# A 512-wide graph layer with its hidden features in partitions, and score rows spread by transfers

### What is the reference?

```python
# L2, per graph of 128 nodes: x [128, 256], adj [128, 128]
H = (adj != 0)
Dn = 1 / (H @ adj[0])                 # 0 where the sum is not positive
Be = 1 / H.sum(axis=0)
conv(x, W, b) = Dn[:, None] * (H @ (Be[:, None] * (H.T @ (x @ W.T)))) + b
h = relu(conv(x, W1, b1))             # [128, 512]
h = layer_norm(h) * gamma + beta      # over the 512 features
y = conv(h, W2, b2) + x
# L3: a score per edge
Xw = X @ Wv + bv;  sj = Xw @ aw[:256];  si = Xw @ aw[256:]
e = leaky_relu(sj[None, :] + si[:, None] + ab, 0.2)
T = A * exp(e);  T = T / T.sum(axis=-1, keepdims=True)
out = relu(sum over k = 0..2 of T^k X @ Wk[k] + bk[k])
```

### Which lines change?

W1 becomes the stationary side of the hidden product, so that its result has features in partitions and the nodes of both graphs in the columns; the turns go, and b1 becomes a column per partition. Dn no longer scales rows of the result: it goes through DRAM into a row on all partitions (`send_dn`, `fetch_dn`) and is multiplied into the mixer on GpSimd (`scale_mixer`). The mean comes from two more columns of 1/512 behind W2. The mean square comes from squares made on ScalarE, summed on VectorE, and two products per pair with two columns (`variance`). `project` becomes two tasks with a bank each. Score rows of pairs 0 to 5 go to DRAM and back to all partitions (`send_scores`, `fetch_scores`) in place of `spread_scores`. All written orders and placements are new, keep_warm stands after mixer:0 in both.

```diff
-        w2_hi, w2_lo = sb("w2_hi", [HC, F], F32R), sb("w2_lo", [HC, F], F32R)
+        w2_hi, w2_lo = sb("w2_hi", [HC, F + 2], F32R), sb("w2_lo", [HC, F + 2], F32R)
...
+            def send_dn(t):
+                sp.wait_ge(S["make_dn"], count("make_dn", t.group * GROUP + GROUP - 1))
+                pairs = slice(t.group * GROUP, (t.group + 1) * GROUP)
+                sp.dma_start(dn_scratch[t.group], flat(dn_col[:, pairs])).then_inc(dn_sent[t.group % DN_SLOTS], 16)
+            def fetch_dn(t):
+                sp.wait_ge(dn_sent[t.group % DN_SLOTS], 16 * (t.group // DN_SLOTS + 1))
+                free(sp, "dn_row", t)
+                sp.dma_start(as_row(of(dn_row, t)), dn_scratch[t.group].rearrange("n k -> (n k)").partition_broadcast(P))\
...
+            def send_scores(t):
+                sp.wait_ge(S["bias_scores"], t.done())
+                n = BY_ROWS.index(t.pair)
+                sp.dma_start(scores_scratch[t.pair], scores[:, t.pair, 1]).then_inc(scores_sent[n % SCORE_SLOTS], 16)
+            def fetch_scores(t):
+                n = BY_ROWS.index(t.pair)
+                sp.wait_ge(scores_sent[n % SCORE_SLOTS], 16 * (n // SCORE_SLOTS + 1))
+                free(sp, "score_row", t)
+                sp.dma_start(as_row(of(score_row, t)), scores_scratch[t.pair].rearrange("n b -> (n b)").partition_broadcast(P))\
...
+            def root_h(t):
+                pool.wait_ge(S["moments_h"], count("moments_h", t.pair))
+                mean, square = moments[:, N_H, t.pair, :, 0], moments[:, N_H, t.pair, :, 1]
+                variance = variance_eps[:, N_H, t.pair]
+                next_step(pool.tensor_tensor(mean_minus[:, N_H, t.pair], mean, mean, ALU.mult))
+                next_step(pool.tensor_tensor(variance, square, mean_minus[:, N_H, t.pair], ALU.subtract))
+                next_step(pool.tensor_scalar(variance, variance, 0.0, EPS_NORM, ALU.max, ALU.add))
+                pool.tensor_tensor(rstd[:, N_H, t.pair], variance, minus_half[:], ALU.pow).then_inc(S["root_h"], 1)
+            def scale_mixer(t):
+                pool.wait_ge(S["copy_mixer"], t.done())
+                pool.wait_ge(dn_fetched[t.group % DN_SLOTS], 16 * (t.group // DN_SLOTS + 1))
+                rows = of(dn_row, Turn(t.group * GROUP + GROUP - 1))[:, :, t.pair % GROUP].rearrange("p n b -> p b n")
+                pool.tensor_tensor(of(mixer, t), of(mixer, t), rows, ALU.mult).then_inc(S["scale_mixer"], 1)
...
             def mix(t):
                 bank = take(t, "mix")
                 pe.wait_ge(S["make_x2"], t.done())
-                pe.wait_ge(S["copy_mixer"], t.done())
+                pe.wait_ge(S["scale_mixer"], t.done())
...
-                    for c in range(FC):
-                        last = three(bank[:, :], (of(zT_hi, t)[:, c, b], of(zT_lo, t)[:, c, b]),
-                                     (w1_hi[:, c, :], w1_lo[:, c, :]), c == 0, c == FC - 1)
+                    for r in range(HC // 2):
+                        at = slice((half * (HC // 2) + r) * P, (half * (HC // 2) + r + 1) * P)
+                        for c in range(FC):
+                            last = three(halves(bank)[:, r], (w1_hi[:, c, at], w1_lo[:, c, at]),
+                                         (flat(of(zT_hi, t)[:, c]), flat(of(zT_lo, t)[:, c])), c == 0, c == FC - 1)
...
-                    for c in range(HC):
-                        last = pe.transpose(bank[:, c * P:(c + 1) * P], of(hidden, t)[:, b, c * P:(c + 1) * P], ident[:, :])
+            def variance_product(t):
+                bank = bank_of("project_b", t)[:, F + 2:F + 2 + 2 * PAIR]
+                pe.wait_ge(S["fold_squares"], t.done())
+                for b in range(PAIR):
+                    last = pe.matmul(bank[:, 2 * b:2 * b + 2], of(squares, t)[:, 0, b], mean_cols[:], start=True, stop=True)
+                last.then_inc(S["variance"], 1)
...
-                act.activation(flat(of(hidden, t)), flat(of(hidden, t)), ACT.Relu).then_inc(S["relu_hidden"], 1)
+            def square_a(t):
+                act.wait_ge(S["relu_h_a"], t.done())
+                free(act, "squares", t)
+                act.activation(as_row(of(squares, t)), bank_of("hidden_a", t)[:, :], ACT.Square).then_inc(S["square_a"], 1)
+            def square_b(t):
+                act.wait_ge(S["split_h_b"], count("split_h_b", t.pair))
+                act.activation(bank_of("hidden_b", t)[:, :], bank_of("hidden_b", t)[:, :], ACT.Square).then_inc(S["square_b"], 1)
...
+            def raise_hidden(half, task, source):
...
+                    for r in range(HC // 2):
+                        part, c = halves(bank_of(source, t))[:, r], half * (HC // 2) + r
+                        last = dve.tensor_scalar(part, part, b1_cols[:, c:c + 1], 0.0, ALU.add, ALU.max)
+                    last.then_inc(S[task], 1)
...
+            def sum_squares(t):
+                dve.wait_ge(S["square_a"], count("square_a", t.pair))
+                dve.wait_ge(S["square_b"], count("square_b", t.pair))
+                whole = as_row(of(squares, t))
+                dve.tensor_tensor(whole, bank_of("hidden_b", t)[:, :], whole, ALU.add).then_inc(S["sum_squares"], 1)
+            def fold_squares(t):
+                dve.wait_ge(S["sum_squares"], t.done())
+                dve.tensor_tensor(of(squares, t)[:, 0], of(squares, t)[:, 0], of(squares, t)[:, 1], ALU.add).then_inc(S["fold_squares"], 1)
+            def moments_h(t):
+                dve.wait_ge(S["variance"], t.done())
...
+                for b, source in enumerate(("project_a", "project_b")):
+                    dve.tensor_copy(moments[:, N_H, t.pair, b, 0:1], bank_of(source, t)[:, F:F + 1])
+                dve.tensor_copy(moments[:, N_H, t.pair, :, 1], bank_of("project_b", t)[:, F + 2:F + 2 + 2 * PAIR:2]).then_inc(S["moments_h"], 1)
...
-                for b in range(PAIR):
-                    last = dve.scalar_tensor_tensor(of(x3, t)[:, b], halves(bank_of("convolve", t))[:, b],
-                                                    dn_col[:, t.pair, b:b + 1], of(x2_twice, t)[:, b], ALU.mult, ALU.add)
-                last.then_inc(S["sum_x3"], 1)
+                dve.tensor_tensor(flat(of(x3, t)), bank_of("convolve", t)[:, :], flat(of(x2_twice, t)), ALU.add).then_inc(S["sum_x3"], 1)
```

More of the change, by code:

```diff
@@ L26 @@
 PE_ORDER = """
[L27 to L30, removed]
@@ new lines @@
+    neighbors:2@3 neighbors:3@4 mixer:1@6 mixer:2@7 aggregate:2@1 neighbors:4@2 mixer:3@3 aggregate:3@6 self:4@1 flip_x1:0@4
+    neighbors:5@5 aggregate:4@2 make_g:0@6 values:0@0 neighbors:6@4 mixer:4@5 keys:0@2 neighbors:7@1 flip_x1:1@6 self:5@7
+    mixer:5@3 weigh:0@5 aggregate:5@2 values:1@4 keys:1@6 flip_x1:2@5 flip_x1:3@3 mixer:6@1 weigh:1@2 aggregate:6@7
+    make_scores:0@6 values:2@2 keys:2@5 flip_x1:4@7 spread:1@1 mixer:7@3 self:6@6 self:7@1 weigh:2@3 flip_x1:5@5
+    gather_w:1@6 keys:3@7 make_bias:0@3 keys:4@6 weigh:3@0 values:3@4 weigh:4@7 aggregate:7@3 keys:5@6 spread:3@5
@@ new lines @@
+    make_mean:0@0 weigh:5@7 values:4@3 mix:0@1 mix:1@6 values:5@5 spread:5@0 gather_w:3@7 hidden_b:0@1 hidden_a:0@6
+    gather_w:5@7 flip_x1:6@0 hidden_a:1@2 flip_x1:7@4 hidden_b:1@7 keys:6@3 project_b:0@0 project_a:0@6 mix:2@1 variance:0
+    keys:7@2 weigh:6@4 hidden_a:2@7 mix:3@3 project_b:1@1 weigh:7@5 variance:1 hidden_b:2@4 spread:7@2 project_a:1@0
+    convolve:0@6 values:6@3 gather_w:7@5 hidden_b:3@2 mix:4@6 project_a:2@7 mix:5@0 values:7@1 convolve:1@5 project_b:2@4
+    hidden_a:3@3 flip_x3:0@6 variance:2 hidden_a:4@1 hidden_b:4@0 hop_two_b:0@5 hidden_a:5@6 hop_two_a:0@2 project_a:3@3
@@ new lines @@
+    project_b:3@4 convolve:2@7 mix:6@1 project_a:4@0 variance:3 mix:7@2 flip_x3:1@5 hidden_b:5@7 hidden_b:6@1 hop_two_a:1@6
+    hop_two_b:1@2 hidden_b:7@5 project_b:4@3 hidden_a:6@4 hidden_a:7@7 variance:4 project_b:5@2 project_a:5@6 project_a:6@1
+    variance:5 convolve:3@4 project_b:6@0 hop_one:0@3 gather_one_b:0@4 gather_one_a:0@5 convolve:4@2 variance:6
+    project_b:7@6 convolve:5@3 project_a:7@7 flip_x3:2@2 variance:7 hop_zero:0@4 gather_one_a:1@5 gather_one_b:1@3
+    flip_x3:3@0 flip_x3:4@1 hop_two_a:2@4 hop_two_b:2@2 hop_two_b:3@6 convolve:6@7 hop_two_a:3@0 convolve:7@1 hop_two_a:4@2
@@ new lines @@
+UNIT_SPLIT = """
+    xT:0@0 xT:1@1 xT:2@2 xwb:0@3 xwb:1@4 xT:3@5 xT:4@6 xwb:2@7 xT:5@8 xwb:3@9 xwb:4@10 xT:6@11 x1T:0@0 xwb:5@1 xT:7@3
+    xwb:6@4 x1T:1@2 xwb:7@5 x1T:2@7 x1T:3@9 x1T:4@6 x1T:5@10 zT:0@0 zT:1@8 hT_b:0@1 hT_a:0@2 x1T:6@4 x1T:7@7 hT_a:1@11
+    hT_b:1@3 zT:2@9 zT:3@5 projected_parts:0@6 hT_a:2@10 hT_b:2@0 projected_parts:1@8 zT:4@1 hT_b:3@2 zT:5@9 x3T:0@3
+    hT_a:3@11 hT_b:4@6 hT_a:4@4 projected_parts:2@7 hT_a:5@8 zT:6@0 zT:7@10 x3T:1@5 projected_parts:3@1 hT_b:5@2 hT_b:6@11
+    hT_b:7@7 hT_a:6@9 hT_a:7@4 projected_parts:4@6 projected_parts:5@0 hop:0@10 x3T:2@2 projected_parts:6@8 x3T:3@1 x3T:4@9
+    projected_parts:7@11 hop:1@6 x3T:5@0 x3T:6@4 hop:2@7 x3T:7@3 hop:3@8 hop:4@11 hop:5@10 hop:6@5 hop:7@2"""
@@ L150 @@
+    edgesT:3@4 edgesT:4@0 edgesT:5@1 edgesT:6@2 edgesT:7@3"""
```

(94 more changed lines are left out.)

295 lines of the change are left out of this document (144 added, 151 removed).

### What does the profiler show before the change?

The page is one execution under the profiler, slowest core; times in us unless marked ns, Lnnn a source line. Parts: engine busy times, 40 slices in busy tenths (PEclk is TensorE's granted clock), DMA queues, the critical chain, the costliest instruction groups (busy, mean ns, idle before and its releaser), DMA issues.

```text
span 206.6 us, 4810 instructions; the slowest of 8 cores (206.1 to 206.6 us)
## 1 busy us (share of the span) xinstructions
PE 195.9 (95%) x1525; PEld 188.6 (91%) x1525; DVE 160.4 (78%) x527; ACT 146.4 (71%) x322; POOL 146.9 (71%) x260
## 2 busy tenths in 40 slices
PE   8899899999999999999999999999999999999940
PEld 8799899999999979999899889999999999999930
DVE  1654777686485799985999789986599995998993
ACT  5679889999983898756874874584539977757522
POOL 5396999999999988098684911287957594765783
PEclk9999999999999999999999999999999999999996
DMA  4899986567100000000000000001000023011004
GB/s 130 233 285 255 290 237 191 150 180 199 51 29 2 2 3 0 0 3 0 2 2 3 0 0 3 2 16 40 0 3 0 0 93 89 27 56 51 30 24 152
DMA packets 10261, 14.62 MB, mean 71 GB/s; under 512 B 1398, under 2 KB 5884, under 8 KB 10236
## 3 DMA queue, kind: packets, MB, share of 16 engines
q1 hardware_dynamic: 10236, 14.31, 23.7%
HBM read 12.21 MB, written 2.10 MB: 69 GB/s over the span
## 4 chain that ended last, share of the span: by engine, by line
PE 81%; DMA 5%; DVE 5%; SPq 4%; POOL 2%; issue 1%; POOLq 0%
PE bank L818 22%; PE bank L819 21%; PE bank L820 21%; DMA adj_in<-in_nodes_t 5%; PE bank L939 4%; PE bank L980 3%; PE bank L838 3%; PE bank L999 3%; SPq L614 2%; SPq L562 1%; PE bank L970 1%; PE bank L1049 1%; PE bank L848 1%; SPq L558 1%; POOL units_middle L766 1%
## 5 line engine op out<-in xcount | busy, mean ns | idle before, releaser
L818 PE MATMUL bank<-w_hi,units_split 128*128 128x256 f32 (+1 forms) x160 | 50.3, 314 | 1.6 <-DVE w_lo L1332 0.9
L819 PE MATMUL bank<-w_lo,units_split 128*128 128x256 f32 (+1 forms) x160 | 48.7, 305 | 0.0
L820 PE MATMUL bank<-w_hi,units_split 128*128 128x256 f32 (+1 forms) x160 | 48.7, 304 | 0.0
L818 PEld LDWEIGHTS bank<-w_hi,units_split 128*128 128x128 f32 x160 | 30.2, 189 | 3.0 <-DVE w_lo L1332 1.1
L820 PEld LDWEIGHTS bank<-w_hi,units_split 128*128 128x128 f32 x160 | 30.1, 188 | 1.4
L819 PEld LDWEIGHTS bank<-w_lo,units_split 128*128 128x128 f32 x160 | 30.2, 188 | 1.0
L742 POOL TENSOR_TENSOR rstd<-variance_eps,minus_half 128x2 f32<-128x2 f32 x39 | 27.3, 700 | 3.1
L1160 ACT ACTIVATE units_middle<-units_middle,offset,rstd 128x256 f32<-128x256 f32 x48 | 26.0, 592 | 4.3 <-POOL offset L745 4.1
L1370 DVE TENSOR_TENSOR units_split<-bank,units_split 128x512 fp32r<-128x512 f32 x32 | 21.5, 681 | 5.3 <-ACT units_split L1150 5.2
L1385 DVE BATCH_NORM_STATS2 stats<-units_middle 128x6 f32<-128x256 f32 x48 | 17.4, 410 | 4.1 <-POOL units_middle L766 4.1
L818 PE MATMUL bank<-wk_hi,units_split 128*128 128x256 f32 x64 | 18.4, 288 | 0.0
(11 more groups left out here) (180 smaller groups left out, 669.6 us busy)
## 6 DMA issues: line engine op xcount, KB each, us to landing
xT_in<-in_nodes_t SPq DMA_DIRECT2D x8, 256.0 KB, 8.2
x_in<-in_nodes SPq DMA_DIRECT2D x8, 256.0 KB, 3.5
out<-y_out SPq DMA_DIRECT2D x7, 256.0 KB, 2.0
adjT_in<-in_nodes_t SPq DMA_DIRECT2D x8, 128.0 KB, 7.0
adj_in<-in_nodes_t SPq DMA_DIRECT2D x8, 128.0 KB, 8.6
masks_in<-in_nodes SPq DMA_DIRECT2D x8, 128.0 KB, 5.6
adj_c<-in_nodes_t SPq DMA_DIRECT2D x8, 128.0 KB, 3.2
units_wide<-in_w SPq DMA_DIRECT2D x2, 512.0 KB, 4.4
```

The lines of the kernel that those rows point to most:

```text
L818: pe.matmul(dst, rows[0], columns[0], start=start, stop=False)
L819: pe.matmul(dst, rows[0], columns[1], start=False, stop=False)
L820: return pe.matmul(dst, rows[1], columns[0], start=False, stop=stop)
```

### What were the times without the change?

| | |
|---|---|
| time, median of 3 runs | 209.36 us (208.9 to 210.07) |
| profiled execution: span of its slowest core, the time that the profile has for it | 206.6 us (all cores 206.1 to 206.6, clock 0.985 to 0.990) |
| TensorE busy | 195.9 us, 95% |
| VectorE busy | 160.4 us, 78% |
| ScalarE busy | 146.4 us, 71% |
| GpSimd busy | 146.9 us, 71% |
| TensorE, 64 turns of the hidden layer (L999) | 272 ns each as drawn, overlapping |
| TensorE, 16 turns of scores (L1049) | 271 ns each as drawn, overlapping |
| VectorE, scaling 128x512 (L1488), x16 | 742 ns each |
| VectorE, statistics 128x512 (L1385), x16 | 682 ns each |
| ScalarE, maximum 128x1024 (L1245), x8 | 1057 ns each |
| GpSimd, subtraction 128x256 of the mixer (L696), x8 | 739 ns each |

### Did it help?

The kernel now needs 14.3% more time.

| | before | after |
|---|---|---|
| time, median | 209.72 us | 239.19 us |
| ratio, 95% interval | | 1.143 (1.135 to 1.150) |
| profiled span, slowest core | 206.6 us | 237.3 us |
| TensorE busy | 195.9 us | 198.8 us |
| VectorE, ScalarE, GpSimd busy | 160.4, 146.4, 146.9 us | 163.0, 146.2, 157.1 us |

The account below looks back on a forecast made before the run. It took issue of products on TensorE as the bound: -8.4 us of turns and +4.1 us of added products give -4.3 us, with 1 us given back for GpSimd. From 209.4 us it predicted 206.0 us, range 203.3 to 209.6.

Parts of the forecast that it names:

- the two transfers of a score row take perhaps 4 us against 0.5 us of turning: Score rows of six pairs: sending through DRAM and fetching back takes perhaps 4 us, where turning on TensorE took 0.5 us.
- 12 us of other products stand between the hop and its gathering: TensorE's order: 12 us of other products lie between a pair's hop and gathering, set against the score row's transfers.
- The sum on TensorE: TensorE's products, removed against added: -8.4 + 4.1 = -4.3 us.
- 8.4 us of turns less: On TensorE, 64 hidden-layer turns removed, 7.1 us, and 12 score turns of six pairs, 1.3 us.
- 4.1 us of added products: On TensorE, variance products add 3.2 us and the hidden products' new form 0.9 us.
- The variance products: Added on TensorE: 16 products of two columns, 32 instructions, 3.2 us, priced from eight instructions in 0.79 us.
- the hidden products: On TensorE, per pair 12 of 512 columns at 0.23 us become 24 of 256 at 0.12 us; 0.9 us more in all.
- I give back 1 us: GpSimd's added work, little room from 40 to 80 us but room from 80 us on: 1 us of gain given back.
- the 9 us forecast: GpSimd's added work: eight mixer scalings at 0.74 us and two small steps per pair at 0.2 us, some 9 us.
- The danger that the prediction named: GpSimd's 9 us precede second-norm roots in 40 to 80 us, TensorE waits for most: 212 us; slower had chance 0.14.
- ScalarE, forecast 1 us up: ScalarE's work over the kernel: about 1 us more.
- VectorE, forecast level: VectorE's work about level: four additions with maximum, two sums and three copies replace two scalings and the statistics.

Follow-up runs that it names:

- score sends apart: Changed kernel, 8 B rows of each score send going 512 B apart in DRAM, each fetch reading an input row that nothing writes: 207.84 us, one run, against 209.26 us.
- the turns back: Changed kernel with score rows of pairs 1 to 5 made on TensorE again, pair 0 still through DRAM: 211.91 us against 209.8 us, ratio 1.011.

### Why was the prediction wrong?

**The main cause.** Sending a score row through DRAM took about 16 us on the profiled core (the two medians added; 12.5 to 16.5 us over the cores), not the 4 us that the prediction gave it. On the profiled core a send of 128 rows of 8 B, side by side in 1 KB of DRAM, landed in 6.8 us in the median, and the fetch of that 1 KB to all partitions in 9.1 us. ScalarE, which works in a written order, stood before the scores for up to 8.6 us at a time. TensorE was idle for 27.8 us more than before, and worked at a mean granted clock between 0.64 and 0.77 of full speed in the 7 to 9 us after each pause, which cost 7.3 us by an estimate from these figures. With the score rows of five of the six pairs made on TensorE again, the kernel took 211.9 us instead of 239.2, 1.1% more than before instead of 14.3%.

**The step that failed** was the price, "the two transfers of a score row take perhaps 4 us against 0.5 us of turning". The prediction names no row for it, and in the sum it was put at nothing, as hidden behind other products. The trace of the kernel before had no transfer of this form; the nearest, a load of 128 KB and a store of 256 KB in full rows, landed there in 3.2 and 2.0 us, 5.2 us for both and so more than the 4 us already. The layout is what was missed. With 128 rows of 512 B sent, 64 times the bytes, a send landed in 1.7 us and the fetch in 3.2 us, and the kernel took 211.3 us. With rows of 8 B, but 512 B apart, a send landed in 1.4 us, and the kernel, its fetches reading an untouched row of an input, took 207.8 us. So small rows side by side are slow to write here, and a fetch that then reads them back lands late too (6.3 to 11.3 us against 3.1 to 5.0 us behind wide rows), even where only one was made in the whole kernel (5.5 to 11.6 us). Send and fetch of that one took 12.0 to 14.6 us together in three kernels, the fetch long where the send was short; whether the fetch is slow or the writes were not over is open. The Trainium skill, "DMA: Bandwidth & Descriptors", section "Specifications", says that below 512 B the DMA engine reads, modifies and writes. If the length of a row alone made a landing late by this, rows of 8 B would be late wherever they go; with rows apart they landed as fast as rows of 512 B (1.4 and 1.7 us), so length alone is not the condition here, and whether the engine rewrites no run shows. That neighbouring rewrites of one piece of DRAM wait for each other would fit all runs, but none shows it.

**"12 us of other products stand between the hop and its gathering".** The hop is the product that makes the scores of a pair, the gathering the one that uses the edge weights made from them. The distance was there: with score sends apart, from the scores to the first product of the gathering, 12.9 to 24.4 us on one core. But it was not all free for the transfers. From the start of `sum_edges` to that product another 5.2 to 5.4 us passed for the pairs with the least room, so some 7 to 8 us were left (12.9 - 5.4 and 13.6 - 5.2). In the change the way from the scores to `sum_edges` took 14 to 21 us (pairs 2 and 3, from 164.3 to 178.4 us and from 166.5 to 187.0 us). With the fast transfers it fitted but for waits of up to 3.2 us.

**The sum on TensorE,** 8.4 us of turns less against 4.1 us of added products, -4.3 us, held: idle and low clock taken out, TensorE's work shrank by about 4.4 us. With score sends apart, where no long pause lowered the clock, it was busy for 191.1 to 192.7 us over the cores, before for 195.0 to 196.4 us, 4.1 us less in the mean. The variance products cost 0.34 us for four instead of 0.40, the hidden products 0.12 us each as read.

**"I give back 1 us" for GpSimd.** With ten of the twelve score turns back (1.1 us), the sum of products alone would give a gain of about 3 us; the kernel lost 2.1 us. What the traces show in its place is waiting of TensorE in the last layer: behind 120 us it waited 4.1 to 5.0 us on each core, before 0.2 us, 2.3 us of it for GpSimd's split of a product's input, and that also with the added work of GpSimd taken out. That is enough to eat the gain, and the prediction has no term for it. GpSimd was busy for 157.4 us instead of 146.9, the 9 us forecast and a little more. The danger that the prediction named, that this work comes ahead of GpSimd's roots for the second norm in 40 to 80 us and TensorE waits for most of it, up to 7 us, did not come to that size: with the turns back TensorE was busy for 38.0 to 39.6 of these 40 us, and with GpSimd and the transfers of Dn as in the change, but score sends apart, for 39.6 to 40.0 us on another chip. The transfers of Dn, 16 B rows side by side, were not priced at all; what they cost is open. The kernels with GpSimd's added work taken out and with rows of 512 B for Dn had ratios of 1.001 and 1.002 against 1.011, but ran on another chip than the 1.011, so neither share is shown.

**ScalarE and VectorE** came out the other way round, with little weight: ScalarE, forecast 1 us up, was level (146.4 to 146.2 us), and VectorE, forecast level, was 2.6 us more busy.

### What carries over to other kernels?

Before a column is sent through DRAM to become a row, look at how its pieces lie there, not at the bytes: here 1 KB in 128 neighbouring pieces of 8 B was slower than 64 KB in rows of 512 B, and the reading back was late as well. Where an engine works in a written order, a transfer that is late costs what stands behind it on that engine, then TensorE's idle time, and then its clock; here the last alone was 7.3 us by estimate. Of the work between a result and its use, take off what must still be done with the result before it counts as room for a transfer. If a small remainder is to be explained, run the kernels that are compared on one chip. If landing times of a form are not in the trace, the range must hold several times the nearest one.

### What did the runs show of the hardware?

- Rows of 8 B side by side in DRAM (128 of them, 1 KB): landing 3.4 to 7.9 us in the median over the cores, up to 13.4 us. The same rows 512 B apart: 1.4 to 1.7 us. Rows of 512 B: 1.5 to 2.2 us.
- Reading 1 KB of DRAM to all 128 partitions is not slow by itself: 3.1 to 5.0 us behind sends of wide rows, 3.0 to 4.5 us from an input. From a place just written in 8 B pieces it took 6.3 to 11.3 us.
- One such row written in 8 B pieces and read back, alone in its kernel: 12.0 to 14.6 us from the issue of the send to the landing of the fetch, in three kernels on all cores, however the time was shared between the two.
- Loads of 256 KB beside sends of 128 rows of 16 B landed in 4.1 to 6.8 us on one chip and in 6.9 to 8.4 us on another; beside sends of 512 B rows on the first in 4.2 to 4.9 us. The cause of the spread is not shown.
- After pauses of 5 to 14 us TensorE stood at the lower of its two clock levels (1.2 GHz, starts 0.21 us apart) before it was back at 2.4 GHz (0.12 us apart); the mean granted clock of the 7 to 9 us behind each pause was 0.64, 0.77 and 0.65.
